# Column stage of a spectral attention layer: where ScalarE evicts the narrow product within its order

**Profile.** How to read it: one execution, slowest core, us unless ns; L and a number is a source line. 1 busy time by engine, 2 the same in 40 slices (tenths; PEclk the granted TensorE clock), 3 DMA queues, 4 the chain that set the end, 5 groups by cost and what they waited for, 6 DMA issues and landing times. The chain is left out here.

```text
span 3238.9 us, 102671 instructions
## 1 busy us (share of the span) xinstructions
PE 3019.5 (93%) x41592; PEld 2429.0 (75%) x41592; DVE 2102.3 (65%) x5527; ACT 1965.3 (61%) x3105; POOL 1217.6 (38%) x1693
## 2 busy tenths in 40 slices
PE   5999999999999999999999979999799999688886
PEld 5888888888888888888888856666688888444443
DVE  3645655645546556556555556777577778599997
ACT  3555555555555555555555535666577777499997
POOL 4533424424424334334333335666000000166665
PEclk9999999999999999999999989999899999899997
DMA  2425534534444454355245378775966664888772
GB/s 89 71 50 107 87 63 97 87 73 89 78 83 96 68 87 104 55 95 108 46 78 88 63 187 244 222 218 164 197 162 156 164 160 119 173 190 187 182 167 69
DMA packets 369532, 390.32 MB, mean 121 GB/s; under 512 B 193606, under 2 KB 333994, under 8 KB 368810
## 3 DMA queue, kind: packets, MB, share of 16 engines
q1 hardware_dynamic: 369066, 383.77, 53.7%
HBM read 220.09 MB, written 163.58 MB: 118 GB/s over the span
## 5 line engine op out<-in xcount | busy, mean ns | idle before, releaser
L716 DVE TENSOR_TENSOR c_s<-c_lin,c_ph 128x384 f32<-128x384 f32 x1152 | 638.4, 554 | 722.0 <-ACT c_lin L617 715.8
L617 ACT ACTIVATE c_lin<-c_ph,c_coef 128x384 f32<-128x384 f32 x1152 | 720.0, 670 | 461.0 <-PE c_ph L478 448.7
L492 PE MATMUL c_pv<-c_w,c_s 128*64 128x96 f32 x13824 | 656.0, 249 | 0.0
L492 PEld LDWEIGHTS c_pv<-c_w,c_s 128*64 128x64 f32 x13824 | 583.9, 137 | 95.9 <-issue 95.9
L389 POOL CAST c_x_hi<-c_xn 96x384 fp32r<-96x384 f32 x384 | 193.1, 503 | 1086.6 <-ACT c_xn L609 1084.6
L609 ACT ACTIVATE c_xn<-c_px,c_shift,c_rstd 96x384 f32<-96x384 f32 x384 | 254.3, 662 | 389.0 <-PE c_px L461 387.2
L473 PE MATMUL c_ph<-c_x_hi,c_w_hi 97*128 97x384 f32 x1152 | 429.7, 373 | 2.0 <-POOL c_x_hi L389 1.5
L391 POOL TENSOR_TENSOR c_x_lo<-c_xn,c_x_hi 96x384 fp32r<-96x384 f32 x384 | 385.3, 1003 | 30.8
L478 PE MATMUL c_ph<-c_x_lo,c_w_hi 97*128 97x384 f32 x1152 | 391.0, 339 | 0.1
L474 PE MATMUL c_ph<-c_x_hi,c_w_lo 97*128 97x384 f32 x1152 | 388.5, 337 | 0.0
L473 PEld LDWEIGHTS c_ph<-c_x_hi,c_w_hi 97*128 97x128 f32 x1152 | 216.4, 188 | 68.2 <-issue 25.7
(11 more groups left out here) (151 smaller groups left out, 5099.2 us busy)
## 6 DMA issues: line engine op xcount, KB each, us to landing
rows<-r_seg SPq DMA_DIRECT2D x256, 192.0 KB, 3.2
zt<-u SPq DMA_DIRECT2D x384, 96.0 KB, 2.2
wide<-zt SPq DMA_DIRECT2D x96, 384.0 KB, 6.4
m_a<-rows SPq DMA_DIRECT2D x96, 288.0 KB, 5.5
c_xl<-in_x SPq DMA_DIRECT2D x32, 768.0 KB, 5.2
res<-in_x SPq DMA_DIRECT2D x96, 256.0 KB, 4.3
t<-res SPq DMA_DIRECT2D x96, 256.0 KB, 3.1
r_t<-t SPq DMA_DIRECT2D x32, 768.0 KB, 6.0
```

The source lines that it names most:

```text
L492: last = nc.tensor.matmul(pv[SIDE * half:SIDE * (half + 1), i % 2, C * j:C * (j + 1)], s[:, i % 2, m, at:at + SIDE], w2[:, m, :], start=(m ...
L617: nc.scalar.activation(lin[:, m, :], ph[:, m, 0:BN], ACT.Identity, bias=coef[:, m, 1:2], scale=coef[:, m, 2:3]).then_inc(lin_ready, 1)
L716: nc.vector.tensor_tensor(s[:, i % 2, m, :], lin[:, m, :], ph[:, m, 0:BN], ALU.mult).then_inc(h_free, 1)
```

**Timings so far.**

- time, median of 3: 3241.73 us
- profiled execution: time: 3241.68 us
- profiled execution: span: 3238.9 us
- column stage, first spectrum product to last narrow eviction: 2295.4 to 2776.3 us
- a2, b, e evictions (L1467, L1469, L1471), median: 724, 628, 720 ns, x120 each
- narrow eviction (L1490), median: 732 ns, x80
- busy share of the whole span: PE 93%, DVE 65%, ACT 61%

**Reference program.**

```python
h = relu(bn1(einsum('bnc,hc->bnh', x, w1)))        # 192 channels
X = fft(h, axis=1, norm='ortho')
xr = relu(X.real * rd - X.imag * idg + rb)
xi = relu(X.imag * rd + X.real * idg + ib)
y = ifft(xr + 1j * xi, axis=1, norm='ortho').real
o = bn2(einsum('bnh,ch->bnc', y, w2))              # back to 96 channels
```

**Patch.** ScalarE's three evictions of a spectrum get a third call of `between` behind them. The narrow eviction moves to it from the place between a2 and b, for both halves (in chunk u = 0 and in chunk u = 2). The evictions of the column product in chunk u = 1 stay where they are. No instruction is added or taken away.

```diff
--- before.py
+++ after.py
@@ -1470,6 +1470,7 @@
                 between(1)
                 nc.scalar.activation(e[:, c % 2, 0:n, :], real, ACT.Identity, bias=ib[:, u:u + 1], scale=i_[:, u:u + 1])\
                     .then_inc(e_ready, 1)
+                between(2)
 
             def negative(it, c):
 
@@ -1508,11 +1509,11 @@
 
                 def between(k):
 
-                    if u == 0 and k == 0 and 0 <= G - 2 and (more or G - 2 < GROUPS_):
+                    if u == 0 and k == 2 and 0 <= G - 2 and (more or G - 2 < GROUPS_):
                         keep_narrow(it, G - 2, 1)
-                    if u == 1 and 0 <= G - 2 and (more or G - 2 < GROUPS_):
+                    if u == 1 and k < 2 and 0 <= G - 2 and (more or G - 2 < GROUPS_):
                         keep_columns(it, G - 2, k + 2)
-                    if u == 2 and k == 0 and 0 <= G - 1 and (more or G - 1 < GROUPS_):
+                    if u == 2 and k == 2 and 0 <= G - 1 and (more or G - 1 < GROUPS_):
                         keep_narrow(it, G - 1, 0)
 
                 if c < STEPS or more:
```

**After the run.** The edit saved 1.0% of the run time.

The changed kernel takes 3208.03 us (median of 4 runs, 3205.34 to 3210.74), the kernel before 3241.27 us in the same comparison. The ratio is 0.9899, 95% interval 0.9885 to 0.9913: about 33 us less. The profiled execution took 3210.74 us with a span of 3207.9 us.

What follows compares the result with a forecast made beforehand. TensorE was taken to set the pace, with some 20 us idle to win; most of 16.0 us before the column products plus a little of the rest made 17 us off 3241.73, so 3225 us, range 3219 to 3236.

Steps and rivals of the forecast that it cites:

- the moved evictions fit into ScalarE's wait: Last chunk of a group: b and e (about 0.63 and 0.73 us) move into ScalarE's 1.70 us wait for the narrow product.
- a2, b and e end ahead of the narrow product: ScalarE, last chunk of a group: they end near 2422.9, before the product at 2423.24, so the narrow eviction is not delayed.
- the way to a slower kernel that the forecast named: Late e delays the narrow eviction about 0.5 us; second narrow product waits in 40 groups; slower by over 0.2%: chance 0.04.
- The price given for it: The late narrow eviction, with nothing regained, was said to end the time at about 3255 us.
- VectorE starts chunk u = 2 over a microsecond earlier: Last chunk of a group: VectorE's first operation needs b, so it starts well over a microsecond earlier.
- the ceiling: Column stage: PE is busy 429.7 of 450 us, so some 20 us of its idle time is all there is to win.
- the main term: PE's idle time before the column products of L1427, waiting for VectorE's copies: most of 16.0 us to be won.
- the copies come half a microsecond earlier: Next chunk: b no longer behind a narrow eviction of up to 0.81 us; both copies about half a microsecond earlier.

**Why the prediction was right in its mechanism and wrong in its size.**

**The main cause.** Before, TensorE stood 36.0 us of the column stage in front of the third and fourth column products of the groups, waiting for VectorE to copy out the first two; VectorE was late because in two of three chunks ScalarE evicted b only after the narrow product. With the narrow eviction behind e, the weight loads of these products wait 1.0 us in the stage and not 36.0 us, and the stage takes 447.7 us and not 480.9 us. That the copies are the link is shown by moving them alone: with ScalarE's new order kept and VectorE's copies put behind its other operations, the stage grew by 14.3 us to 462.0 us, and the weight-load waits by 14.3 us, to 15.3 us. With ScalarE's old order kept and each copy put one operation earlier, the kernel took 3230.41 us, 11 us less. So moved copies show 11 to 14 us of the 33; that the rest went the same way rests on the 35.0 us of waits that are gone where the stage lost 33.2 us.

**Right: nothing is added, and the moved evictions fit into ScalarE's wait.** The forecast was that a2, b and e end ahead of the narrow product. In the changed kernel the narrow eviction of chunk u = 2 still waits for its product, 0.26 us where it waited 1.64 to 1.70 us, and in each of the 40 groups it starts 0.42 us after the product's last matmul has started, as before. The narrow products waited for an eviction no more than before (2.3 us in two waits at the end of the stage, in both kernels), so the way to a slower kernel that the forecast named, a late narrow eviction that holds up the second narrow product, did not occur. The price given for it does not add up either: 0.5 us in each of 40 groups would be 20 us and end at about 3262 us, not 3255.

**Right: VectorE starts chunk u = 2 over a microsecond earlier.** Around one group of six bins, the kernel before (start us, length us) and, in the last two lines, the changed one:

```profile
2411.62 0.81 ACT L1490 ACTIVATE m_g<-m_pw 128x768 f32<-128x768 f32 x1 [1.64 <-PE m_pw L1410]
...
2412.94 0.56 DVE L1552 SCALAR_TENSOR_TENSOR m_top<-m_a,m_b 128x384 f32<-128x384 f32 x1 [1.82 <-ACT m_b L1469]
...
2414.44 1.57 PE L1427 MATMUL m_pq<-m_g,back 128*128 128x192 f32 x8
...
2416.95 0.55 DVE L1599 COPY wide<-m_pq 128x384 f32<-128x384 f32 x1
...
2410.02 0.55 DVE L1554 SCALAR_TENSOR_TENSOR m_top<-m_a,m_b 128x384 f32<-128x384 f32 x1
2410.26 0.81 ACT L1491 ACTIVATE m_g<-m_pw 128x768 f32<-128x768 f32 x1 [0.26 <-PE m_pw L1410]
```

VectorE's first operation (m_top) came 1.32 us after the start of the narrow eviction (2412.94 against 2411.62) and now comes about 0.25 us ahead of it.

**Wrong: the ceiling.** The forecast took PE's idle time, some 20 us in 450, as all there was to win, and 16.0 us before the column products as the main term; it came to 17 us off, and 33 us were measured. The step that failed is the reading of busy matmul rows as work. In the stage of before PE's rows are busy for 453.62 of 480.9 us; in the changed kernel, with the same matmuls, for 439.02 of 447.7 us (stretch, its length, busy time of PE and PEld with their counts, then the other engines):

```profile
2295.40:2776.30 480.90, 453.62 (x6325) 407.57 (x6326) 374.09 (x686) 345.67 (x637) 0.00 (x0) 1.00 0.66 155
2298.20:2745.90 447.70, 439.02 (x6326) 409.05 (x6327) 371.60 (x686) 343.23 (x638) 0.00 (x0) 0.99 0.72 166
```

So 14.6 us of the "busy" time was waiting, and 18.6 us of the gain was visible idle time; together they make the 33.2 us. The wait before the column products was mis-sized: 16.0 us by the matmul rows of 440 us (16.9 us in the whole stage), but 36.0 us by the weight loads, of which 35.0 us went. The waits in the kernel before, whole column stage (total us, times, longest us), of the weight loads for the column (L1427), spectrum (L1389) and narrow products (L1404, L1410), then of the matmuls of L1427, and last of the changed kernel's weight loads:

```profile
PEld m_pq L1427 <- issue: 36.0, 78, 1.0
PEld m_px L1389 <- issue: 20.1, 5, 15.6
PEld m_pw L1404 <- issue: 2.8, 3, 1.3
PEld m_pw L1410 <- issue: 2.0, 1, 2.0
...
PE m_pq L1427 <- issue: 16.9, 47, 0.7
...
PEld m_pq L1427 <- issue: 1.0, 3, 0.4
```

A matmul's row is longer than the distance to the next one in a dense stream (0.326 against about 0.18 us in the column product), so the row's tail covers the start of a wait that follows it: 78 waits here, of which the matmul rows of the same stage show 47 and 16.9 us. The Trainium skill, page "Perfetto Trace Analysis", section "Identifying the Most-Contended Engine", calls matmul busy time a poor measure of how close TensorE is to its peak, and points to the weight loads' busy share beside the achieved share of peak arithmetic. The traces agree: in these two stages the weight loads were busy for 407.57 of 480.9 us (85%) and 409.05 of 447.7 us (91%), the same work in less time. The same page, section "Tensor Engine Instruction (MATMUL, LD_WEIGHTS)", says that the end of a matmul in a profile is estimated and not observed, which fits rows that stay "busy" into a wait.

**Wrong in size: the copies come half a microsecond earlier.** Measured from the start of the first column product, the two copies of this six-bin group began 2.51 and 3.57 us later before (2416.95 and 2418.01 against 2414.44), and 1.30 and 2.36 us later now (2414.38 and 2415.44 against 2413.08): 1.2 us earlier. The forecast counted only that b of chunk u = 0 is no longer held up, and left VectorE's earlier finish of chunk u = 2 out of the sum. The runs show that the copies come after the later of the two. With the narrow eviction moved in chunk u = 2 alone the kernel took 3241.35 us, no gain: in the next chunk, u = 0, VectorE then waited for b in 38 of 39 groups, 88.9 us in all. With it moved in chunk u = 0 alone it took 3225.68 us: b was ready in that chunk, but VectorE was still busy with the chunk before. Both together gave 33 us, twice the sum of the parts.

**What to carry to other kernels.**

Where a matmul stream waits for a buffer, read the size of the wait from the weight loads that start the next part of the stream, not from the idle time of the matmul rows, and expect an estimate: here 35.0 us for 33.2 us. An eviction that has to wait for a product should not stand ahead of one whose data is there and whose consumer is an engine that feeds TensorE back. Where two things hold the same instruction, undoing one of them may show nothing; try both before either is called harmless.

**What the runs showed of the hardware that was not expected.**

The recorded length of a matmul is not its cost in a stream. One column product's row is 0.326 us long (median), but eight of them fill 1.57 us, so on average they start (1.57 - 0.326) / 7 = 0.18 us apart. A wait that breaks such a stream therefore shows shorter in the matmul rows than it is: 0.44 us in the matmul row and 0.70 us in the weight-load row for the same wait, in the kernel with the eviction moved in chunk u = 0 alone. Over the stage of the kernel before it was 16.9 us against 36.0 us, and what the change gained there, 33.2 us, lies near the second number.
